# The normalisation of x, moved from VectorE to ScalarE, in a kernel of chunked attention with a memory and a routed feed-forward layer

## The chip, the cores and the metric

The kernel runs on all 8 cores of one Trainium2 chip; each core takes two of the 16 sequences, 4096 rows of 1024. The metric is the device time of the slowest core in microseconds, as the median of several runs.

## The reference

```
x = x + attn(layernorm(x))       # 16 heads of 64, chunks of 64 rows
x = x + ffn(layernorm(x))        # 16 x 4 experts, one row in 16 goes to each

attn: q, k, v = x Wq^T, x Wk^T, x Wv^T;  k = k / |k|
  for each chunk:
    out = softmax(masked q k^T / 8) v + 0.1 q M
    for each row t:  M = M - alpha (M k_t) k_t^T + beta v_t k_t^T
  out Wo^T
layernorm: (x - mean) / sqrt(var + 1e-5), over the 1024 features
```

## The kernel before

A first phase computes the attention in 32 tiles of 128 rows (64 rows of each of the two sequences), a second one the feed-forward layer. The tiles are software-pipelined: one turn of the loop, `i`, normalises x of tile `i + 2`, transposes it for tile `i + 1`, projects k, v and q of tile `i`, solves the triangular system of the memory's update of tile `i - 2` by powers of a matrix (A, B, and the product W), and ends tile `i - 3` with the last factor (AI5), the states M and H, the output projection and the sum with x. Every engine has a fixed order of instructions, and semaphores alone tie them together. In a turn VectorE has the normalisation last; the next turn begins on it with AI5 and the fifth copy of W, for which TensorE's `factor(e, 5)` waits. ScalarE's turn ends with the last copies of the powers A and B, and begins with the copy of the attention's output, o.

Of the kernel before, what the change touches and what calls it, by code (L numbers as in the profile page):

```python
# [6 lines left out]
F32 = mybir.dt.float32  # L7
BF16 = mybir.dt.bfloat16
AF = mybir.ActivationFunctionType
ALU = mybir.AluOpType  # L10
# [6 lines left out]
NT = 32  # L17
# [24 lines left out]
def build_nc():  # L42
# [30 lines left out]
    with ExitStack() as ctx:  # L73
# [26 lines left out]
        s_y = sem("y_y")  # L100

        phase_a(nc, ctx, sb, ps, sem, locals())
        phase_b(nc, ctx, sb, ps, sem, locals())
    return nc
# [19 lines left out]
def choice_ln(s, env, n):  # L124
    rstd, s_ln = env["rstd_y"][n % 2], env["s_yln"]
    s.wait_ge(env["s_ystat"], 3 * n + 3)
    if n > 1:
        s.wait_ge(env["s_y"], n - 1)
    s.activation(rstd[:, 0:1], env["mv_y"][n % 2][:, 1:2], AF.Ln, bias=env["cst"][:, 0:1]).then_inc(s_ln, 1)  # L129
    s.wait_ge(s_ln, 2 * n + 1)  # L130
    s.activation(rstd[:, 1:2], rstd[:, 0:1], AF.Exp, scale=-0.5).then_inc(s_ln, 1)
# [9 lines left out]
def phase_a(nc, ctx, sb, ps, sem, env):  # L141
# [21 lines left out]
    s_ln = sem("s_ln")  # L163
    s_xn = sem("s_xn")
    s_tx = sem("s_tx")
# [47 lines left out]
    with ExitStack() as pa:  # L213
# [12 lines left out]
        x_sb = env["xy_sb"] + [sb(pa, f"x{b}", [128, 1024], F32) for b in range(3)]  # L226
        bst = sb(pa, "bst", [128, 12], F32)
        mv = sb(pa, "mv", [128, 2], F32)
        rstd = sb(pa, "rstd", [128, 2], F32)
        xn_tm = sb(pa, "xn_tm", [128, 1024])  # L230
        xn_fm = [sb(pa, f"xnf{b}", [128, 1024]) for b in range(2)]
        kaq_fm = [sb(pa, f"kaq{b}", [128, 2048]) for b in range(3)]
# [34 lines left out]
        def heads(ap):  # L267
            return ap.rearrange("p (h c) -> p h c", c=64)
# [8 lines left out]
        def xbuf(t):  # L277

            return x_sb[(t + 3) % 7]
# [115 lines left out]
        def act(s):  # L395
            def ln_first(t):
                s.wait_ge(s_stat, 3 * t + 3)
                s.activation(rstd[:, 0:1], mv[:, 1:2], AF.Ln, bias=cst[:, 0:1]).then_inc(s_ln, 1)

            def ln_second(t):  # L400
                s.wait_ge(s_ln, 2 * t + 1)
                s.activation(rstd[:, 1:2], rstd[:, 0:1], AF.Exp, scale=-0.5).then_inc(s_ln, 1)

            def power_a(u, k, src):
                s.wait_ge(s_pa, 5 * u + k)
                s.copy(A[k][:], src).then_inc(s_a, 1)  # L406

            def power_b(u, k):
                s.wait_ge(s_pb, 4 * u + k)
                s.copy(B[k][:], psX).then_inc(s_b, 1)  # L410

            def k_half(i, hf):
                s.wait_ge(s_pk, 2 * i + hf + 1)
                s.copy(kraw[:, hf * 512:hf * 512 + 512], (psD0, psD1)[hf][:, :]).then_inc(s_kraw, 1)  # L414

            def v_half(i, hf):
                s.wait_ge(s_pv, 2 * i + hf + 1)
                s.copy(v_tm[i % 3][:, hf * 512:hf * 512 + 512], (psD0, psD1)[hf][:, :]).then_inc(s_v, 1)

            def q_half(i, hf):  # L420
                s.wait_ge(s_pq, 2 * i + hf + 1)
                s.copy(q_fm[i % 3][:, hf * 512:hf * 512 + 512], (psD0, psD1)[hf][:, :]).then_inc(s_q, 1)

            def o_copy(e):
                s.wait_ge(s_po, e + 1)
                s.copy(o_fm[:, :].rearrange("p (a s c) -> p s a c", a=8, s=2),  # L426
                       psY.rearrange("p (s a c) -> p s a c", s=2, a=8)).then_inc(s_o, 1)

            s.wait_ge(s_prep, 2)
            ln_first(0)  # L430
            ln_second(0)
            for i in range(-1, NT + 3):
                u, e, j = i - 2, i - 3, i - 1
                proj = 0 <= i < NT
                solve = 0 <= u < NT - 1
                attend = 0 <= u < NT
                if 0 <= e < NT:
                    o_copy(e)
                if proj:
                    k_half(i, 0)  # L440
                if solve:
                    power_a(u, 1, psY)
                    power_b(u, 1)
                if proj:
                    k_half(i, 1)
                if solve:
                    power_a(u, 2, psX)
                if proj:
                    v_half(i, 0)
                if solve:  # L450
                    power_b(u, 2)
                if proj:
                    v_half(i, 1)
                    s.wait_ge(s_kmax, i + 1)
                    s.activation(rk[:], kss[:], AF.Ln).then_inc(s_rk, 1)
                if solve:
                    power_a(u, 3, psX)
                if proj:
                    s.wait_ge(s_rk, 2 * i + 1)
                    s.activation(rk[:], rk[:], AF.Exp, scale=-0.5).then_inc(s_rk, 1)  # L460
                if i + 2 < NT:
                    ln_first(i + 2)
                if proj:
                    q_half(i, 0)
                if solve:
                    power_b(u, 3)
                if attend:
                    s.wait_ge(s_pden, u + 1)
                    if u > 0:
                        s.wait_ge(s_pn, u)  # L470
                    s.activation(rden[:], psY, AF.Ln).then_inc(s_lden, 1)
                if i + 2 < NT:
                    ln_second(i + 2)
                if attend:
                    s.wait_ge(s_lden, u + 1)
                    s.activation(rden[:], rden[:], AF.Exp, scale=-1.0).then_inc(s_rec, 1)  # L476
                if i == -1:
                    s.wait_ge(s_const, NCONST)
                    s.activation(ab_sb[:, :], ab_sb[:, :], AF.Exp, scale=-1.0).then_inc(s_esig, 1)
                if 0 <= j < NT:  # L480
                    s.wait_ge(s_pg, j + 1)
                    if j < NT - 1:
                        s.copy(heads(g_sb[:, :]), gram_scores[:, :, 0, :]).then_inc(s_g, 1)
                    s.activation(heads(PT[j % 2][:, :]), gram_scores[:, :, 1, :], AF.Exp, scale=0.125).then_inc(s_exp, 1)
                if proj:
                    q_half(i, 1)
                if solve:
                    power_a(u, 4, psY)
                    power_b(u, 4)
                if i >= NT + 1:  # L490
                    choice_ln(s, env, 2 * (i - NT - 1))
                    choice_ln(s, env, 2 * (i - NT - 1) + 1)
# [350 lines left out]
        def dve(v):  # L843
            def stats(t):
                xt = xbuf(t)
                v.wait_ge(s_x[t % 7], 64 * (t // 7 + 1))
                if t > 0:
                    v.wait_ge(s_ln, 2 * t)
                v.bn_stats(bst[:, 0:6], xt[:, 0:512]).then_inc(s_stat, 1)
                v.bn_stats(bst[:, 6:12], xt[:, 512:1024]).then_inc(s_stat, 1)  # L850

            def gather_stats(t):
                v.wait_ge(s_stat, 3 * t + 2)
                v.bn_aggr(mv[:, 0:2], bst[:, 0:12]).then_inc(s_stat, 1)

            def normal(t):
                v.wait_ge(s_ln, 2 * t + 2)
                if t > 0:
                    v.wait_ge(s_tx, t)
                v.tensor_scalar(xn_tm[:], xbuf(t)[:], mv[:, 0:1], rstd[:, 1:2],  # L860
                                ALU.subtract, ALU.mult).then_inc(s_xn, 1)

            def factor(u, k):
                v.wait_ge(s_pw, 6 * u + k + 1)
# [2 lines left out]
            def x1_half(e, hf):  # L867
                if hf == 0:
                    if e > 1:
                        v.wait_ge(s_x1st[e % 2], 32 * (e // 2))  # L870
                v.wait_ge(s_pwo, 2 * e + hf + 1)
                v.tensor_add(x1_sb[e % 2][:, hf * 512:hf * 512 + 512], xbuf(e)[:, hf * 512:hf * 512 + 512],
                             (psD0, psD1)[hf][:, :]).then_inc(s_x1, 1)

            prep = Signal(s_prep)
            prep.on(v.memset(ones3[:], 1.0))
            prep.on(v.memset(cst[:, 0:1], 1e-5))
            stats(0)
            gather_stats(0)
            normal(0)  # L880
            prep.on(v.memset(onesblk[:], 0.0))
            prep.on(v.memset(H_sb[:], 0.0))
            prep.on(v.memset(M_sb[:], 0.0))
# [4 lines left out]
            for i in range(-1, NT + 3):  # L888
# [10 lines left out]
                if i + 2 < NT:  # L899
                    stats(i + 2)  # L900
# [45 lines left out]
                    factor(u, 3)  # L946
                if ends:
                    x1_half(e, 1)
                if i + 2 < NT:
                    normal(i + 2)  # L950
                if i == -1:

                    v.wait_ge(s_esig, 1)
# [15 lines left out]
        with nc.Block() as block:  # L969
            block.gpsimd(pool)  # L970
            block.sync(sync)
            block.scalar(act)
            block.tensor(pe)
            block.vector(dve)
# [490 lines left out]
```

## Time and profile before

| | before |
|---|---|
| time, median of 3 runs | 1421.52 us (1416.52 to 1424.74) |
| profiled execution: time; span of its slowest core | 1416.86 us; 1415.0 us |
| TensorE busy (matmuls; weight loads) | 1157.3 us, 82%; 757.6 us, 54% |
| VectorE busy | 915.3 us, 65% |
| ScalarE busy | 801.8 us, 57% |
| GpSimd busy | 678.3 us, 48% |
| mean granted clock of TensorE, by core | 0.931 to 0.938 |
| 300 to 500 us: TensorE, VectorE, ScalarE, GpSimd busy | 177.17, 132.99, 110.79, 136.12 us |
| 700 to 900 us: TensorE, VectorE, ScalarE, GpSimd busy | 172.00, 133.54, 110.05, 135.67 us |

The busy times are of the profiled execution's slowest core. The last two lines are stretches in the middle of the attention phase, which ends near 945 us. The shares of the whole span mix the two phases, of which the diff touches only the first.

### The profile page before, as it was taken

What the parts mean: (1) busy time and instruction counts of PE and PEld (TensorE: products, weight loads), DVE (VectorE), ACT (ScalarE), POOL (GpSimd) and SP (SyncE); (2) the same over time, 40 slices, a digit from 0 to 9 for tenths busy, and PEclk for the clock granted to TensorE, in tenths of its full rate; (3) what the DMA queues carried; (4) which work ended last, traced back from release to release, by engine and by line L of the source; (5) the groups of instructions that cost most, each with busy time, mean ns of one, the idle gap of its engine ahead of it and who ended that gap; (6) DMA issues with size and microseconds to landing.
All of it is one profiled execution on the core that took longest, in us unless ns stands there. A gap on an engine that the chain in (4) does not pass through costs nothing. (4 is left out here: it accounts for less than half of the span.)

```text
span 1415.0 us, 69901 instructions; the slowest of 8 cores (1395.1 to 1415.0 us)
## 1 busy us (share of the span) xinstructions
PE 1157.3 (82%) x30156; PEld 757.6 (54%) x30156; DVE 915.3 (65%) x1186; ACT 801.8 (57%) x1178; POOL 678.3 (48%) x564
## 2 busy tenths in 40 slices
PE   1688888888988888888888979897667779887898
PEld 0355556555555555565555556554434456544665
DVE  2146676676666667576667766664569477795776
ACT  0155555555555555555545546555339876488765
POOL 3276666775756767566775756676401000011000
PEclk9789999999999999999999999998769899988999
DMA  9822222232222222222222222123224484752947
GB/s 160 149 43 42 41 50 50 50 51 41 48 47 47 52 46 43 41 54 47 50 50 41 49 46 46 32 38 59 58 69 164 127 263 133 242 159 67 299 125 235
DMA packets 75162, 122.20 MB, mean 86 GB/s; under 512 B 13408, under 2 KB 38000, under 8 KB 74864
## 3 DMA queue, kind: packets, MB, share of 16 engines
q1 hardware_dynamic: 48128, 92.30, 21.6%
q0 software_dynamic: 26736, 25.44, 14.0%
q8 instruction: 246, 4.03, 1.2%
q14 instruction: 52, 0.43, 0.1%
HBM read 117.93 MB, written 41.94 MB: 113 GB/s over the span
## 5 line engine op out<-in xcount | busy, mean ns | idle before, releaser
L865 DVE CAST W<-psW 128x1024 bf16<-128x1024 f32 x155 | 189.1, 1220 | 77.0 <-PE psW L665 76.8
L406 ACT CAST A<-psXY 128x1024 bf16<-128x1024 f32 x124 | 125.5, 1012 | 120.4 <-PE psXY L600 120.4
L410 ACT CAST B<-psXY 128x1024 bf16<-128x1024 f32 x124 | 125.8, 1014 | 81.6 <-PE psXY L600 81.5
L508 PE MATMUL psD<-wk_sb,xnf 128*128 128x512 bf16 x512 | 139.1, 407 | 28.1 <-DMA wk_sb<-wkT 12.4
L518 PE MATMUL psD<-wv_sb,xnf 128*128 128x512 bf16 x512 | 138.1, 407 | 7.7 <-issue 7.7
L545 PE MATMUL psD<-xnf,wq_sb 128*128 128x128 bf16 x2048 | 134.2, 221 | 10.0 <-DMA wq_sb<-wqT 5.4
L1138 POOL TENSOR_TENSOR psel<-permT_sb,gmask_sb 128x256 bf16<-128x256 bf16 x32 | 20.1, 628 | 251.5 <-DVE permT_sb L1370 230.9
L545 PEld LDWEIGHTS psD<-xnf,wq_sb 128*128 128x128 bf16 x2048 | 119.4, 99 | 23.7 <-issue 12.4
L573 PE MATMUL psD<-wo_sb,o_fm 128*128 128x512 bf16 x512 | 128.0, 396 | 3.3 <-ACT o_fm L426 3.1
L365 POOL TENSOR_TENSOR sq_sb<-kraw 128x1024 f32<-128x1024 f32 x32 | 60.6, 1893 | 138.7 <-ACT kraw L414 138.7
L1151 ACT CAST R<-P 128x1024 bf16<-128x1024 f32 (+1 forms) x128 | 110.0, 906 | 7.8 <-PE P L1230 5.5
L377 POOL TENSOR_TENSOR kt<-kraw,rk 128x1024 bf16<-128x1024 f32 x32 | 60.9, 1902 | 111.2 <-ACT rk L460 111.2
L384 POOL TENSOR_TENSOR Pn<-PT,rden 128x1024 bf16<-128x1024 bf16 x32 | 68.5, 2140 | 84.0 <-ACT rden L476 84.0
L426 ACT CAST o_fm<-psXY 128x1024 bf16<-128x1024 f32 x32 | 32.4, 1012 | 120.9 <-PE psXY L723 120.9
L1383 DVE CAST R<-P 128x512 bf16<-128x512 f32 x128 | 81.1, 685 | 25.9 <-PE P L1257 25.5
L508 PEld LDWEIGHTS psD<-wk_sb,xnf 128*128 128x128 bf16 x512 | 46.3, 101 | 84.1 <-issue 42.0
L600 PE MATMUL psXY<-A,B 64*64 64x64 bf16 (+1 forms) x4960 | 74.5, 193 | 17.3 <-issue 12.7
L1187 ACT COPY ring<-P 128x1024 bf16<-128x1024 bf16 x64 | 64.8, 1012 | 39.2 <-PE P L1271 39.2
L600 PE MATMUL psXY<-B,A 64*64 64x64 bf16 x3968 | 61.7, 197 | 30.9 <-issue 28.4
L518 PEld LDWEIGHTS psD<-wv_sb,xnf 128*128 128x128 bf16 x512 | 49.2, 104 | 64.2 <-issue 24.5
L600 PEld LDWEIGHTS psXY<-A,B 64*64 64x64 bf16 x4960 | 57.6, 109 | 45.7 <-issue 45.6
L1230 PE MATMUL P<-psel,xy 64*128 64x256 bf16 x512 | 57.4, 304 | 30.2 <-ACT R L1151 23.0
(144 smaller groups left out, 2686.2 us busy)
## 6 DMA issues: line engine op xcount, KB each, us to landing
out<-ring SPq DMA_DIRECT2D x64, 256.0 KB, 3.9
ring<-f1d SPq DMA_DIRECT2D x56, 256.0 KB, 4.1
ring<-f2d SPq DMA_DIRECT2D x56, 256.0 KB, 5.2
xy<-x SPq DMA_DIRECT2D x68, 128.0 KB, 2.5
f1d<-f1w POOLq DMA_DIRECT2D x128, 64.0 KB, 2.6
f2d<-f2w POOLq DMA_DIRECT2D x128, 64.0 KB, 2.7
x1d<-x1b SPq DMA_DIRECT2D x64, 128.0 KB, 2.6
xy<-x1d SPq DMA_DIRECT2D x32, 256.0 KB, 3.1
```

The lines of the kernel that those rows point to most:

```text
L384: g.tensor_tensor(Pn[:], PT[u % 2][:], rden[:], ALU.mult).then_inc(s_pn, 1)
L406: s.copy(A[k][:], src).then_inc(s_a, 1)
L410: s.copy(B[k][:], psX).then_inc(s_b, 1)
L508: ins = t.matmul((psD0, psD1)[hf][:, :], xn_fm[i % 2][:, kc * 128:(kc + 1) * 128], wk_sb[:, kc * 1024 + hf * 512:kc * 1024 + hf * 512 + 51 ...
L518: ins = t.matmul((psD0, psD1)[hf][:, :], xn_fm[i % 2][:, kc * 128:(kc + 1) * 128], wv_sb[:, kc * 1024 + hf * 512:kc * 1024 + hf * 512 + 51 ...
L545: ins = t.matmul((psD0, psD1)[hf][:, oc * 128:oc * 128 + 128], wq_sb[:, kc * 1024 + col:kc * 1024 + col + 128], xn_fm[i % 2][:, kc * 128:( ...
L573: ins = t.matmul((psD0, psD1)[hf][:, :], o_fm[:, oc * 128:(oc + 1) * 128], wo_sb[:, oc * 1024 + hf * 512:oc * 1024 + hf * 512 + 512], star ...
L600: ins = t.matmul(dst[c:c + 64, hr * 64:hr * 64 + width], left[k][r:r + 64, hr * 64:hr * 64 + 64], right[k][r:r + 64, hr * 64:hr * 64 + width],
L865: v.tensor_copy((Wf if k == 5 else W[k % 2])[:], psW[:, 0:1024]).then_inc(s_w, 1)
L1151: s.copy(gather_place(n, q)[:, 0:h, :, :], gathered_ps(q)[:, 0:h, :, :]).then_inc(s_ga, 1)
L1187: s.copy(rows_sb[k], rows_ps[k]).then_inc(s_sa, 1)
L1383: v.tensor_copy(place(2 * p)[:, 4 * hf:4 * hf + 4, :, :], half_tiles(P[u % 3][:, 0:512])).then_inc(s_iv, 1)
```

## The change

The layernorm's subtraction and multiplication of x, one VectorE instruction over a tile with the mean and the reciprocal deviation as its two scalars, becomes one ScalarE activation (Identity) with the reciprocal deviation as scale and a bias of minus the mean times it. Two activations over one column make that bias: minus the mean, and its product with the reciprocal deviation. The instruction stands at the end of ScalarE's turn as it stood at the end of VectorE's.

```diff
-        rstd = sb(pa, "rstd", [128, 2], F32)
+        rstd = sb(pa, "rstd", [128, 4], F32)
...
             def ln_first(t):
                 s.wait_ge(s_stat, 3 * t + 3)
                 s.activation(rstd[:, 0:1], mv[:, 1:2], AF.Ln, bias=cst[:, 0:1]).then_inc(s_ln, 1)
+                s.activation(rstd[:, 2:3], mv[:, 0:1], AF.Identity, scale=-1.0).then_inc(s_ln, 1)
 
             def ln_second(t):
-                s.wait_ge(s_ln, 2 * t + 1)
+                s.wait_ge(s_ln, 4 * t + 2)
                 s.activation(rstd[:, 1:2], rstd[:, 0:1], AF.Exp, scale=-0.5).then_inc(s_ln, 1)
+                s.wait_ge(s_ln, 4 * t + 3)
+                s.activation(rstd[:, 3:4], rstd[:, 2:3], AF.Identity, scale=rstd[:, 1:2]).then_inc(s_ln, 1)
+
+            def normal(t):
+                s.wait_ge(s_ln, 4 * t + 4)
+                if t > 0:
+                    s.wait_ge(s_tx, t)
+                s.activation(xn_tm[:], xbuf(t)[:], AF.Identity, bias=rstd[:, 3:4], scale=rstd[:, 1:2]).then_inc(s_xn, 1)
...
             ln_second(0)
+            normal(0)
             for i in range(-1, NT + 3):
...
                 if solve:
                     power_a(u, 4, psY)
                     power_b(u, 4)
+                if i + 2 < NT:
+                    normal(i + 2)
...
             def stats(t):
...
-                    v.wait_ge(s_ln, 2 * t)
+                    v.wait_ge(s_ln, 4 * t)
...
-            def normal(t):
-                v.wait_ge(s_ln, 2 * t + 2)
-                if t > 0:
-                    v.wait_ge(s_tx, t)
-                v.tensor_scalar(xn_tm[:], xbuf(t)[:], mv[:, 0:1], rstd[:, 1:2],
-                                ALU.subtract, ALU.mult).then_inc(s_xn, 1)
...
             gather_stats(0)
-            normal(0)
...
                 if ends:
                     x1_half(e, 1)
-                if i + 2 < NT:
-                    normal(i + 2)
```

## Rows read from the trace of the kernel before

**Rows 1.** Waits of TensorE, 300 to 900 us: total us, times, longest us.
```profile
PE psW L665 <- DVE W L865: 26.3, 17, 3.2
```

**Rows 2.** Timeline of one tile: start us, duration us, instruction, idle before.
```profile
527.64 4.08 DVE L860 TENSOR_SCALAR xn_tm<-xy,mv,rstd 128x1024 bf16<-128x1024 f32 x1
...
527.90 0.41 PE L600 MATMUL psXY<-A,B 64*64 64x32 bf16 x28
...
531.64 0.68 DVE L896 TENSOR_TENSOR AI<-psXY,eye 128x512 bf16<-128x512 f32 x1
532.24 1.21 DVE L865 CAST W<-psW 128x1024 bf16<-128x1024 f32 x1
...
533.70 0.45 PE L665 MATMUL psW<-W,AI 64*64 64x64 bf16 x32 [0.92 <-DVE W L865]
```

**Rows 3.** Timeline of ScalarE, the end of that tile and the next one's start.
```profile
519.31 1.06 ACT L476 ACTIVATE rden<-rden 128x1024 f32<-128x1024 f32 x1
520.97 1.01 ACT L483 CAST g_sb<-psXY 128x1024 bf16<-128x1024 f32 x1 [0.60 <-PE psXY L589]
...
529.37 1.01 ACT L426 CAST o_fm<-psXY 128x1024 bf16<-128x1024 f32 x1 [3.36 <-PE psXY L723]
```

## The prediction

> The change acts in the attention phase, which ends near 945 us of the 1415. There TensorE is the busiest engine, and its order of work is fixed, so what counts is where it waits. In the 600 us from 300 to 900, which hold 20 tiles, its longest entry in the waits is for VectorE's copy of W, 26.3 us [rows 1], or 1.32 us a tile.
>
> The rows of one tile show why. TensorE finishes the last power of A at about 528.3, but VectorE then runs the normalisation from 527.64 for 4.08 us, so AI5 and the copy of W that follow it start only at 531.64 and 532.24, and TensorE idles before the product with AI5 [rows 2]. With the normalisation gone from VectorE, AI5 can start near 528.4 and the copy of W can end near 530.4, about 2 us before TensorE comes to that product. The wait should vanish. It occurs in the 28 tiles that have both a normalisation and a solve: 28 x 1.32 = 37 us.
>
> On ScalarE the normalisation should take about 1.06 us, as the Exp over the same 128x1024 f32 does, and it falls into the 3.36 us in which ScalarE waits before the copy of o [rows 3]. Two small activations add perhaps 0.4 us ahead of the Exp of rden; the copy of g waited 0.60 us behind it, which takes most of that [rows 3]. I take back 3 us of the 37 for it and for new waits of TensorE elsewhere: 1421.5 - 34 = 1387.5.
>
> The strongest way to the other side: the two small activations and their semaphores sit in the chain from the row sums to g and the normalised scores, and if the freed wait only turns into another of TensorE's, 0.5 us x 28 tiles makes it slower, 1436 us.
>
> I predict 1388 us, with 1372 to 1408 as the range; faster 0.85, within half a per cent 0.10, slower 0.05.

## The result and the profile after

With the normalisation on ScalarE the kernel took 1384.77 us (median of 4 runs, 1382.32 to 1387.43) against 1422.26 us for the kernel before, timed beside it: a ratio of 0.9742, with a 95% interval of 0.9704 to 0.978, which is 37 us less. The profiled execution took 1386.95 us. Ratios and their intervals, here and below, are of undisturbed executions alone (one further down, at 1413.35 us with a granted clock of 0.82 on half of the cores, is left out) and can differ by some 0.002 from the quotient of two medians.

From the profile page of the kernel after, its span and the engines' busy times. VectorE has lost 107 us of its 915.3, ScalarE has gained 44 on its 801.8.
```profile
span 1385.4 us, 69997 instructions; the slowest of 8 cores (1363.6 to 1385.4 us)
...
PE 1147.8 (83%) x30156; PEld 755.9 (55%) x30156; DVE 808.3 (58%) x1154; ACT 846.2 (61%) x1274; POOL 667.4 (48%) x564
```

The wait of [rows 1] is gone. These are the longest waits of TensorE in the kernel after, 300 to 900 us (total us, times, longest us); no wait for VectorE is among all that it lists. "issue" is time with no releaser that the profile shows, and some of it has grown: for L612, the powers, it was 22.9 us before.
```profile
PE psXY L612 <- issue: 28.3, 27, 2.7
PE psW L677 <- issue: 8.6, 15, 1.0
PE psXY L601 <- issue: 5.3, 25, 0.4
```

The waits of VectorE in the same stretch show the other side: it now waits for TensorE before AI5 and before the last copy of W, 1.2 and 1.0 us a time, where in this stretch it had no wait before AI5 in the kernel before.
```profile
DVE AI L900 <- PE psXY L612: 25.6, 21, 2.1
DVE Wf L870 <- PE psW L677: 22.0, 21, 2.9
```

One tile of the kernel after, all engines, as in [rows 2] (start us, duration us, instruction, idle before). The last power of A is done at 539.5, AI5 starts 0.2 us later, the copy of W ends at 541.5, and TensorE comes to the product with AI5 (L677) only at 542.59, without a wait. Before, AI5 started 3.3 us after that power.
```profile
537.11 1.25 ACT L411 ACTIVATE xn_tm<-xy,rstd 128x1024 bf16<-128x1024 f32 x1
...
539.11 0.41 PE L612 MATMUL psXY<-A,B 64*64 64x32 bf16 x28
...
539.68 0.69 DVE L900 TENSOR_TENSOR AI<-psXY,eye 128x512 bf16<-128x512 f32 x1 [1.10 <-PE psXY L612]
```
```profile
540.29 1.22 DVE L870 CAST W<-psW 128x1024 bf16<-128x1024 f32 x1
...
542.59 0.69 PE L677 MATMUL psW<-W,AI 64*64 64x64 bf16 x32
```

ScalarE in that tile, as in [rows 3]. The Exp of rden now starts 1.40 us after the Ln ahead of it (1.12 us before, from 518.19 to 519.31), since the small Exp of the deviation and the product for the bias stand between; the copy of g behind it waits 0.29 us, where it waited 0.60. The normalisation itself (537.11, above) lies in the wait before the copy of o.
```profile
529.45 1.02 ACT L481 ACTIVATE rden<-psXY 128x1024 f32<-128x1024 f32 x1
530.37 0.19 ACT L403 ACTIVATE rstd<-rstd 128x1 f32<-128x1 f32 x1
530.65 0.29 ACT L405 ACTIVATE rstd<-rstd 128x1 f32<-128x1 f32 x1
530.85 1.04 ACT L486 ACTIVATE rden<-rden 128x1024 f32<-128x1024 f32 x1
532.18 1.01 ACT L493 CAST g_sb<-psXY 128x1024 bf16<-128x1024 f32 x1 [0.29 <-PE psXY L601]
...
540.58 1.01 ACT L435 CAST o_fm<-psXY 128x1024 bf16<-128x1024 f32 x1 [2.22 <-PE psXY L735]
```

What a tile gained can be read from the starts of AI5, of which there are 31. On the slowest core of either execution the first and the last are 904.85 us apart before (106.20 to 1011.05) and 870.00 after (107.28 to 977.28): 30.16 and 29.00 us a tile. Over the eight cores the medians of this stretch are 897.4 and 863.4 us, 1.13 us a tile or 34 us in all. Where it went is read from TensorE's busy time, 300 to 900 us, first before (core 6), then after (core 5); the columns are the stretch, its length, the busy time of each engine with its instructions, the granted clock, the DMA's share and GB/s.
```profile
300.00:900.00 600.00, 520.84 (x16266) 340.87 (x16265) 398.21 (x396) 330.60 (x455) 402.87 (x316) 0.97 0.25 47
```
```profile
300.00:900.00 600.00, 534.35 (x16979) 351.39 (x16978) 340.51 (x389) 370.69 (x533) 415.63 (x333) 0.99 0.25 48
```
By the tiles in it (600 / 30.16 and 600 / 29.00) TensorE was idle 3.98 us a tile before and 3.17 after, and busy 26.18 and 25.83. So 0.81 us of the 1.16 is idle time, and 0.35 is the same work done faster: the granted clock of the stretch was 0.97 or 0.98 on every core before and 0.99 on every core after, which is 1 to 2% of 26.18, or 0.26 to 0.52 us. The six cores whose matmul records are complete in both executions (0, 1, 3, 5, 6 and 7) give 0.70 and 0.39 us in the mean, much the same.

Two things about the ends of the phase. Its last turns reach past the 945 us given for it above: the last normalisation begins at 922.27 us, but the last AI5 at 1011.05 and the last output projection near 1031. And the spans of this pair of executions differ by 30 us, not 37, since what lies behind the last AI5 took 404 us before and 408 after; where those 4 us went was not looked into.

### The profile page after: what moved, and what is told of

It is laid out like the page before. It is cut to its first block and busy times, and to the rows that moved or that the text cites. A ratio compares the mean times of both kernels' runs of the same rounds, so it can differ in the third digit from the quotient of the medians.

```text
span 1385.4 us, 69997 instructions; the slowest of 8 cores (1363.6 to 1385.4 us)
## 1 busy us (share of the span) xinstructions
PE 1147.8 (83%) x30156; PEld 755.9 (55%) x30156; DVE 808.3 (58%) x1154; ACT 846.2 (61%) x1274; POOL 667.4 (48%) x564
## 5 line engine op out<-in xcount | busy, mean ns | idle before, releaser
L520 PE MATMUL psD<-wk_sb,xnf 128*128 128x512 bf16 x512 | 133.4, 395 | 29.6 <-DMA wv_sb<-wvT 14.1
L530 PE MATMUL psD<-wv_sb,xnf 128*128 128x512 bf16 x512 | 131.7, 392 | 3.9 <-issue 3.9
L612 PE MATMUL psXY<-A,B 64*64 64x64 bf16 (+1 forms) x4960 | 74.2, 193 | 20.2 <-issue 15.7
L612 PE MATMUL psXY<-B,A 64*64 64x64 bf16 x3968 | 61.3, 196 | 31.3 <-issue 28.8
L612 PEld LDWEIGHTS psXY<-A,B 64*64 64x64 bf16 x4960 | 57.4, 109 | 49.3 <-issue 49.1
```

What stands on the lines that cost most here:

```text
L520: ins = t.matmul((psD0, psD1)[hf][:, :], xn_fm[i % 2][:, kc * 128:(kc + 1) * 128], wk_sb[:, kc * 1024 + hf * 512:kc * 1024 + hf * 512 + 51 ...
L530: ins = t.matmul((psD0, psD1)[hf][:, :], xn_fm[i % 2][:, kc * 128:(kc + 1) * 128], wv_sb[:, kc * 1024 + hf * 512:kc * 1024 + hf * 512 + 51 ...
L612: ins = t.matmul(dst[c:c + 64, hr * 64:hr * 64 + width], left[k][r:r + 64, hr * 64:hr * 64 + 64], right[k][r:r + 64, hr * 64:hr * 64 + width],
```

## Why the old instruction took 4 us: what the trace of the kernel before shows

VectorE's normalisation took 0.89 and 0.81 us in its first two executions, at 9.55 and 17.47 us, when GpSimd ran no tile operation. In the 28 tiles from 100 us on it took 1.37 to 6.17 us, with a median of 4.3. One tile of the kernel before, VectorE first and then GpSimd's timeline:
```profile
555.18 3.91 DVE L860 TENSOR_SCALAR xn_tm<-xy,mv,rstd 128x1024 bf16<-128x1024 f32 x1
```
```profile
553.77 2.13 POOL L391 TENSOR_TENSOR B<-g_sb,mup 128x1024 bf16<-128x1024 bf16 x1
555.84 0.54 POOL L350 DMA_DIRECT2D f2d<-f2w  x1
556.40 2.13 POOL L356 TENSOR_TENSOR PT<-PT,mj 128x1024 bf16<-128x1024 bf16 x1
560.05 0.54 POOL L350 DMA_DIRECT2D f1d<-f1w  x1 [1.52 <-issue]
```
The normalisation that begins at 555.18 ends at 559.09, 0.56 us after GpSimd's product L356 (558.53), and GpSimd's next instruction begins after 1.52 us in which it waited for nothing that the profile shows. Such an end behind a product is found in every one of the 28 tiles: in 6 the normalisation ends 0.55 or 0.56 us behind a product of GpSimd, in 22 it ends 1.11 to 1.15 us behind one. GpSimd waits too: its product L360, which in those 22 tiles begins while the normalisation is still running, took 2.38 us in the median of the 28, and 1.91 in the kernel after. So the two engines take turns there, and the waiting is counted as VectorE's busy time. The experiments ask two things: whether the place of the 4 us is what cost the time, and whether the 4 us are work or waiting.

## Experiments

All three ran beside the kernel before on one chip, where that took 1410.51 us (13 runs); the ratios are to it, and with the change, which was timed on another occasion, only ratios are compared.

**The normalisation kept on VectorE, a few instructions earlier.** The kernel before, with one line moved.
```
                 if solve:
                     factor(u, 2)
...
+                if i + 2 < NT:
+                    normal(i + 2)
...
                 if ends:
                     x1_half(e, 0)
...
                     x1_half(e, 1)
-                if i + 2 < NT:
-                    normal(i + 2)
```


> The kernel before with one instruction moved: the normalisation stays on VectorE and stands ahead of the first half of the sum with x (before the last two copies of W's turn end) instead of behind the second half. Theory (place): what cost the time was that the normalisation, some 4.2 us, stood between the end of one turn and AI5 of the next. In its new place VectorE waits about 2.3 us for TensorE anyway, and 2.4 us more are slack before AI5. It then still takes 3 to 4.5 us, VectorE stays busy about 398 us of the stretch from 300 to 900, but TensorE's wait for the copy of W before the product with AI5 falls from 26.3 us to under 6, and the time is 1383 to 1400 us. Rival (load): what cost the time was VectorE's own work and its getting in GpSimd's way, in whatever place; then the wait moves to other copies of VectorE and the time is 1412 to 1425 us.

Measured: 1378.74 us, ratio 0.976 (0.9717 to 0.9803), as fast as the change itself within the intervals. The wait for W before the product with AI5 is gone. So the gain does not need ScalarE. The expectation missed the length: 1.8 to 2.0 us, not 3 to 4.5, so VectorE was busy 378.02 us of the stretch, not 398. Its groups (times executed, busy us, mean ns, idle before), and one tile, VectorE's and GpSimd's lines of the timeline:
```profile
L860 DVE TENSOR_SCALAR xn_tm<-xy,mv,rstd 128x1024 bf16<-128x1024 f32 x11 | 21.8, 1982 | 0.0
L860 DVE TENSOR_SCALAR xn_tm<-x,mv,rstd 128x1024 bf16<-128x1024 f32 x9 | 16.4, 1817 | 0.0
```
```profile
555.75 2.14 POOL L384 TENSOR_TENSOR Pn<-PT,rden 128x1024 bf16<-128x1024 bf16 x1 [3.11 <-ACT rden L476]
556.15 2.29 DVE L860 TENSOR_SCALAR xn_tm<-xy,mv,rstd 128x1024 bf16<-128x1024 f32 x1
557.83 0.71 POOL L350 DMA_DIRECT2D f2d<-f2w  x1
558.55 2.13 POOL L388 TENSOR_TENSOR A<-g_sb,mlo 128x1024 bf16<-128x1024 bf16 x1
```
Here it waits for one of GpSimd's products and ends 0.55 us behind it (558.44 and 557.89), as in the tile above; from 95 us on it does so in every tile, by 0.54 to 0.57 us. The move thus did two things at once, place and length. The next two runs put the long instruction back, and shorten it where it stood; the long one in another place was not tried.

**Both engines normalise.** The changed kernel, with the old instruction back in its old place in VectorE's order, writing into a tile that nothing reads.
```
+        spare = sb(pa, "spare", [128, 1024])
...
                     x1_half(e, 1)
+                if i + 2 < NT:
+                    v.wait_ge(s_ln, 4 * (i + 2) + 4)
+                    v.tensor_scalar(spare[:], xbuf(i + 2)[:], mv[:, 0:1], rstd[:, 1:2],
+                                    ALU.subtract, ALU.mult)
```


> The changed kernel, with VectorE's old normalisation put back in its old place as well, in tiles 1 to 31, into a spare tile that nothing reads; ScalarE's result is the one used. Theory (place on VectorE): the instruction takes about 4 us again and delays AI5, TensorE's wait for the copy of W is back at 20 to 30 us in the stretch from 300 to 900, and the time goes back to 1410 to 1430 us, though x's normalised tile still comes from ScalarE. Rival (the result comes earlier, or ScalarE's order does it): the time stays at 1380 to 1392 us.

Measured: 1416.05 us, ratio 1.0036 (1.0016 to 1.0056). The whole gain is gone, although x still comes from ScalarE; the rival falls. The wait is back, somewhat larger than expected, as is the instruction. TensorE's wait in the stretch from 300 to 900, and the instruction's groups:
```profile
PE psW L678 <- DVE W L871: 33.1, 17, 2.9
```
```profile
L956 DVE TENSOR_SCALAR spare<-xy,mv,rstd 128x1024 bf16<-128x1024 f32 x12 | 45.9, 3821 | 0.0
L956 DVE TENSOR_SCALAR spare<-x,mv,rstd 128x1024 bf16<-128x1024 f32 x8 | 37.6, 4700 | 0.0
```

**The normalisation on VectorE, in its old place, in a form that takes less.** The kernel before, with an accumulator.
```
+        acc = sb(pa, "acc", [128, 1], F32)
...
                 v.tensor_scalar(xn_tm[:], xbuf(t)[:], mv[:, 0:1], rstd[:, 1:2],
-                                ALU.subtract, ALU.mult).then_inc(s_xn, 1)
+                                ALU.subtract, ALU.mult, accum_out=acc[:, 0:1]).then_inc(s_xn, 1)
```


> The kernel before with the normalisation on VectorE in its old place, in another form of the same instruction: it is told to write out its accumulator too, one column that nothing reads (the normalised tile itself may come out otherwise by it). Theory: most of the 4 us is not work but waiting for GpSimd, since the same instruction took 0.89 and 0.81 us at the start, where GpSimd ran no tile operation. If this form does not wait for GpSimd, it takes about 1.2 to 1.5 us (VectorE's reduction over 128x1024 f32 took 1.21), which fits into the slack before AI5; the wait for the copy of W falls below 6 us and the time is 1383 to 1400 us with the work still on VectorE. Rival: the 4 us belong to the instruction in any form while the other engines are busy; then it takes 3 to 4.5 us as before and the time is 1412 to 1428 us. The Trainium skill, page SBUF — State Buffer, section on contention between the engines' ports, says that a VectorE scalar operation that uses both port pairs has to hold the pair it shares with GpSimd, and that the form that writes out its accumulator does not enter that mode.

Measured: 1377.47 us, ratio 0.9745 (0.97 to 0.9789). In the old place, on the old engine, the instruction took 1.33 us in every tile, alone (at the start) or beside GpSimd, and the gain was all there; TensorE's waits name VectorE no more. Its groups, 300 to 900 us, and one tile of all engines:
```profile
L861 DVE TENSOR_SCALAR_CACHE_REDUCE xn_tm<-xy,mv,rstd 128x1024 bf16<-128x1024 f32 x12 | 16.0, 1333 | 0.0
L861 DVE TENSOR_SCALAR_CACHE_REDUCE xn_tm<-x,mv,rstd 128x1024 bf16<-128x1024 f32 x9 | 12.0, 1333 | 0.0
```
```profile
530.20 1.33 DVE L861 TENSOR_SCALAR_CACHE_REDUCE xn_tm<-xy,mv,rstd 128x1024 bf16<-128x1024 f32 x1
...
530.80 0.41 PE L601 MATMUL psXY<-A,B 64*64 64x32 bf16 x28
530.87 0.55 POOL L351 DMA_DIRECT2D f2d<-f2w  x1
531.43 2.14 POOL L357 TENSOR_TENSOR PT<-PT,mj 128x1024 bf16<-128x1024 bf16 x1
531.45 0.08 DVE L861 DVE_READ_ACCUMULATOR xn_tm<-xy,mv,rstd 128x1 f32 x1
531.45 0.69 DVE L897 TENSOR_TENSOR AI<-psXY,eye 128x512 bf16<-128x512 f32 x1
```
AI5 starts 0.24 us after the power that it needs (531.45 and 531.21). So most of the 4 us was waiting behind GpSimd, and that waiting, in that place, was the cost. This kernel is no replacement: its output is off the reference's by 2.1%, so the form does not leave the same normalised tile. In which operation it differs was not looked into. Less work alone would not explain the shorter time, since the plain form took 0.81 us where it ran alone.

## Why the prediction was right

The kernel took 1384.77 us against 1422.26, a ratio of 0.9742 (0.9704 to 0.978); 1388 was forecast, with 1372 to 1408 as the range. **The main cause:** VectorE's normalisation of x took 4.3 us in the median and stood between the end of one turn of the loop and AI5, the last factor of the memory's update, which TensorE needs early in the next turn. TensorE's wait for what follows AI5 came to 26.3 us in 600, and with the change that wait is gone. It is shown from both sides. With the old instruction put back in its place beside ScalarE's, into a tile that nothing reads, the wait was 33.1 us and the time 1416.05 us, 1.0036 of the kernel before, so all of the gain was lost. With the normalisation left on VectorE, a few instructions earlier, where it took 2.0 us, the time was 0.976 of the kernel before; left in its old place, in a form that took 1.33 us, it was 0.9745.

- *The first step: TensorE's wait for the copy of W, which follows AI5, costs 1.32 us a tile and vanishes, 37 us over 28 tiles, less 3 us for new waits.* Right in the mechanism: no wait for VectorE is left in that stretch. AI5 starts 0.2 us after the power that it needs, as forecast, where it started 3.3 us after it; the copy of W then ends 1.1 us ahead of TensorE, not about 2. In size the sum came out in part by luck. TensorE's idle time fell by 0.81 us a tile, not 1.32, because other gaps grew, such as those before the powers (22.9 to 28.3 us in 600): by these figures some 14 us of the 37 came back, where 3 were allowed. And its busy time fell by 0.35 us a tile, some 10 us, as the granted clock in the middle of the phase rose from 0.97 or 0.98 to 0.99, which was not forecast. The two errors nearly cancel: 1.16 us a tile on the slowest cores, and 34 us over the 30 tiles in the median of the cores, where the forecast was 34. The clock goes with the wait: it was 0.99 or 1.00 on every core of the two other kernels without the wait, and 0.96 to 0.98 where the old instruction was put back. Why the clock rose with the wait gone was not tried.
- *The second step: ScalarE does it in about 1.06 us, in time that it spends waiting.* The place was right, the length too small: 1.25 us. ScalarE's wait before the copy of o fell from 79.0 us in 20 tiles to 56.4 in 21, by 1.26 us a tile, just the length. The estimate was taken from an Exp whose scale was a constant, while the new instruction reads scale and bias from a column each. The Trainium skill, "ScalarE: Activation LUTs", section "What ACT_TABLE_LOAD costs", adds about 93 ns for each such operand; an estimate by its figures for a tile of 1024 is 186 + 0.833 x 1024 + 2 x 93 = 1225 ns, and the trace, with 1252, agrees within 3%.
- *The third step: two small activations delay the Exp of rden (one over the softmax's row sums) by about 0.4 us, which the wait before the copy of g, behind it, mostly takes.* In the tile that was read the Exp starts 0.28 us later, and the wait before the copy of g fell from 0.82 to 0.48 us a tile (16.4 and 9.6 us in 20). Nothing of it reached TensorE that the profile names. The way to a slower kernel, 0.5 us a tile through this chain, did not occur.
- What the prediction did not ask is why an instruction that took 0.81 us at the start took 4.3 later. It took the length as the instruction's own, and for the sum that made no difference. But it hid that no move to another engine was needed. The normalisation left on VectorE, a few instructions earlier, gave as much. And in a form that writes out its accumulator too, in the old place, the instruction took 1.33 us in every tile and the kernel 0.9745 of the time before, though with an output 2.1% off. Its length there does not depend on GpSimd, while the plain form, in all 28 tiles from 100 us on, ended 0.55 to 1.15 us behind one of GpSimd's products. The Trainium skill, "SBUF — State Buffer", section "Who interferes with whom", says that a VectorE operation on one tensor may use a second pair of ports that it shares with GpSimd, that one engine then holds the pair for a whole instruction, and that the form with an accumulator does not do so; the trace, which shows lengths and no ports, agrees, with 1.33 us in all 32 tiles against 0.80 to 6.17.

The three ways, on ScalarE (0.9742), earlier on VectorE (0.976) and in the short form in place (0.9745), can't be told apart within their intervals of about 0.004 on either side. So which engine carried the work made no difference that can be measured here; what counted was that a long instruction no longer stood before AI5. Whether the same 4 us in another place of VectorE's order would have cost nothing was not tried. That TensorE's other gaps grew because it came to them earlier is an argument and was not tried.

## What to carry to other kernels

Look for the wait of the limiting engine and follow it back to the first late instruction: here not the one that it waited for, but a long one two places ahead of it, whose result was not needed for another half turn. When the same instruction is several times longer in the middle of a kernel than at its start, compare its end with the ends of the other engines' instructions before counting its length as work. A few places earlier in the same engine's order, or another form that leaves the same result, may give all that a move to another engine gives.

## What the runs showed of the hardware that was not expected

A waiting VectorE instruction can be passed by a GpSimd instruction that begins later. In the kernel before, one normalisation began on VectorE at 555.18 us, while a product of GpSimd ran until 555.90; it also stood behind the next product, which began only at 556.40, and ended at 559.09, 0.56 us after that one. In 24 of the 28 tiles a product that began after the normalisation ended before it. When it was moved a few instructions earlier it met a single product, which had begun before it, in every one of 28 tiles, and took 2.0 us in the median. Why it did not get in between the two products, in the 0.5 us in which GpSimd issued a DMA, is open.

What TensorE's lower clock costs can be seen in one place of the kernel before: 8 matmuls of v took 3.35 us behind an idle time of 2.58 us, and the same 8 took 1.90 us a tile later, 0.42 and 0.24 us each. The granted clock of the two stretches was 0.56 and 1.00, so mostly the lower and wholly the higher of its two levels, 1.2 and 2.4 GHz.
```profile
507.58 3.35 PE L518 MATMUL psD<-wv_sb,xnf 128*128 128x512 bf16 x8 [2.58 <-issue]
...
537.15 1.90 PE L518 MATMUL psD<-wv_sb,xnf 128*128 128x512 bf16 x8
```
